# Waits that pace the indirect transfers of a routed expert layer

## What was changed

Three waits are added or moved, all in GpSimd's program. A sending of the first half waits until the exponentials of the heads before the current one are done. A sending of the second half waits for 11 + at // 3 finished slot tiles instead of 8 + at // 3, `at` from 0 to 31. Each collected tile of the first half waits for 25 + t finished slot tiles (`COMBINE` is 27). Nothing else moves.

```diff
@@ attention_phase, gpsimd, step
                     if route and sent(b, h) < sent(b, h + 1) <= 2 * HALF:
+                        pool.wait_ge(s["exp"], b * NH + h)
                         route.scatter(pool, 0, sent(b, h) // 2, sent(b, h) % 2)
@@ sparse_phase, gpsimd, gather
                 for t in range(HALF):
+                    if u == 0:
+                        pool.wait_ge(s["down"], COMBINE - 2 + t)
                     finished(pool, s["cm"], u * HALF + t - GY)
@@ sparse_phase, gpsimd
             for at in range(2 * HALF):
-                pool.wait_ge(s["down"], 8 + at // 3)
+                pool.wait_ge(s["down"], 11 + at // 3)
                 route.scatter(pool, 1, at // 2, at % 2)
```

## What the kernel has to compute

```python
x = x + _L1_attn_a_ref(_layernorm(x), ...)   # causal, 16 heads of 8
x = x + _L1_ffn_ref(_layernorm(x), ...)
x = x + _L1_attn_b_ref(_layernorm(x), ...)   # not causal, q and k normed
x = x + _L1_ffn_ref(_layernorm(x), ...)

def _L1_ffn_ref(x, gamma, beta, Wr, br, W1, b1, W2, b2):
    E, K = 8, 2
    xn = (x - mu) * rsqrt(var + LN_EPS) * gamma + beta
    scores, idx = top_k(softmax(xn @ Wr + br), K)
    full = [relu(xn @ W1[e] + b1[e]) @ W2[e] + b2[e] for e in range(E)]
    c = [relu(b1[e]) @ W2[e] + b2[e] for e in range(E)]
    output = sum_k scores_k * (full[idx_k] - c[idx_k] + sum(c))
    return x + output
```

## Where the time went without the edit

| | |
|---|---|
| median of 3 runs | 2225.45 us (2223.03 to 2235.94) |
| profiled execution | 2224.46 us, span 2222.8 us |
| PE busy | 1788.2 us (80%) |
| DVE busy | 1300.7 us (59%) |
| ACT busy | 1148.9 us (52%) |
| POOL busy | 1102.7 us (50%) |
| sendings, POOL L2405 | 64 + 64, 0.97 us of POOL each |
| collecting in the expert phase, POOL L2500 | 96, 0.945 us of POOL each |

### Its profile

One profiled execution on the slowest core, in us unless ns is written; L12 is line 12 of the kernel. 1 busy time (PEld: TensorE's weight loads), 2 busy tenths in 40 slices (PEclk: granted clock), 3 DMA queues, 4 the chain that ended last, 5 costly groups with the idle time before them and its releaser, 6 DMA issues. The chain is left out here.

```text
span 2222.8 us, 42512 instructions
## 1 busy us (share of the span) xinstructions
PE 1788.2 (80%) x14694; PEld 1228.1 (55%) x14694; DVE 1300.7 (59%) x3786; ACT 1148.9 (52%) x2665; POOL 1102.7 (50%) x1925
## 2 busy tenths in 40 slices
PE   3989999796858888785999887999568888879990
PEld 2678888674423334342555545888324443468880
DVE  3478888645735555574777862423287888634232
ACT  2356666643536677452566554444246774654440
POOL 3155665633544554254666584333466554525325
PEclk9999999997968999796899998999678996889995
DMA  6570000000000000000000003667110000147662
GB/s 141 91 239 1 1 1 1 1 1 1 1 0 1 2 1 1 1 1 0 2 2 2 2 31 99 201 184 218 39 27 13 2 2 5 36 133 207 200 188 81
DMA packets 101030, 120.17 MB, mean 54 GB/s; under 512 B 13794, under 2 KB 81875, under 8 KB 100692
## 3 DMA queue, kind: packets, MB, share of 16 engines
q1 hardware_dynamic: 92628, 100.68, 16.4%
q0 software_dynamic: 8192, 16.79, 2.6%
HBM read 86.72 MB, written 30.70 MB: 53 GB/s over the span
## 5 line engine op out<-in xcount | busy, mean ns | idle before, releaser
L2049 ACT ACTIVATE a2prob<-PS 128x512 f32<-128x512 f32 x256 | 144.1, 601 | 89.9 <-PE PS L1818 89.9
L1586 DVE TENSOR_REDUCE a2mx<-PS 128x4 f32<-128x1024 f32 x128 | 156.0, 1219 | 42.5 <-PE PS L1794 41.4
L2500 POOL DMA_INDIRECT gy<-rows_out,pos x96 | 90.7, 945 | 151.8 <-DMA rows_out<-m1byo 61.1
L2049 ACT ACTIVATE a1prob<-PS 128x384 f32<-128x384 f32 x256 | 116.4, 490 | 74.1 <-PE PS L1818 72.6
L2052 ACT ACTIVATE a0prob<-PS 128x1024 f32<-128x1024 f32 x128 | 127.4, 1027 | 52.5 <-PE PS L1818 51.9
L1586 DVE TENSOR_REDUCE a1mx<-PS 128x6 f32<-128x768 f32 x128 | 122.1, 954 | 55.4 <-PE PS L1801 54.5
L1411 POOL TENSOR_SCALAR_AFFINE_SELECT a1prob<-a1prob 128x256 f32<-128x256 f32 x256 | 97.6, 410 | 87.2 <-ACT a1prob L2049 86.4
L2531 DVE TENSOR_SCALAR m1bhid<-PS,m1bwr 128x256 f32<-128x256 f32 x92 | 40.3, 480 | 129.6 <-PE PS L2628 129.6
L2531 DVE TENSOR_SCALAR m1ahid<-PS,m1awr 128x256 f32<-128x256 f32 x92 | 40.3, 480 | 127.2 <-PE PS L2628 127.0
L81 PE MATMUL PS<-identb,parts 128*128 128x128 bf16 x1024 | 83.6, 233 | 28.4 <-DVE parts L1601 12.9
L81 PEld LDWEIGHTS PS<-identb,parts 128*128 128x128 bf16 x1024 | 67.2, 104 | 47.7 <-issue 36.3
(11 more groups left out here) (531 smaller groups left out, 5150.6 us busy)
## 6 DMA issues: line engine op xcount, KB each, us to landing
m1awr<-in_wtab SPq DMA_DIRECT2D x46, 514.0 KB, 3.8
m1bwr<-in_wtab SPq DMA_DIRECT2D x46, 514.0 KB, 3.9
cv_im<-turned SPq DMA_DIRECT2D x48, 129.0 KB, 4.3
rows_in<-la_blank SPq DMA_DIRECT2D x46, 128.0 KB, 2.3
m1axin<-rows_in SPq DMA_DIRECT2D x46, 128.0 KB, 3.8
rows_out<-m1ayo SPq DMA_DIRECT2D x46, 128.0 KB, 1.9
m1bxin<-rows_in SPq DMA_DIRECT2D x46, 128.0 KB, 3.9
rows_out<-m1byo SPq DMA_DIRECT2D x46, 128.0 KB, 1.9
```

The costliest lines, as they stand in the source:

```text
L1586: v.tensor_reduce(mx[:, 2 * j:2 * j + 2, :], MB[:, :, 0:SEG * seg_len].rearrange("p h (s n) -> p h s n", n=seg_len), AX.X, ALU.max).then_i ...
L2049: act.activation(prob[:, h % RING, 0:n_prob], SB[(b * NH + h) % NSB][:, 0:n_prob], ACT.Exp, scale=scale).then_inc(s["exp"], 1)
L2500: pool.indirect_dma_start(gy[:, (u * HALF + t) % GY, k, :], None, ys[u], bass.IndirectOffsetOnAxis(ap=pos[:, u, k, t:t + 1], axis=0))\
```

## Forecast, written ahead of the run

The prediction took TensorE as the bound where the change acts. It summed 2225.4 us before, 9.6 us of expert-phase stalls and 1 us in the last attention to 2236 us, range 2224 to 2247 us.

## Measured

Run time went up by 0.55%.

| | before | after |
|---|---|---|
| median of 29 runs | 2226.07 us (2210.54 to 2237.68) | 2237.36 us (2223.68 to 2250.34) |
| ratio | | 1.0055, 95% interval 1.0035 to 1.0074 |
| profiled execution | 2224.46 us | 2236.61 us, span 2234.9 us |
| idle of POOL ahead of the sendings `rows_in<-m1bn` (page, part 5) | 61.5 us | 101.3 us |

A forecast was written before the change was run, and what follows sets the result against it.

The forecast's parts named there:

- The late sendings: Expert phase, run twice: the last two sendings delay slot tile 23's load, stalling TensorE 4.8 us each time, 9.6 us added.
- the landings: Expert phase, after the last two sendings: their rows land in 1.9 us, then slot tile 23's load takes 3.9 us.
- its slow side: At the expert-phase stalls: they may lower TensorE's granted clock for some tiles, giving 2248 us.
- The wait in the last attention: Can hold GpSimd a head, about 1.3 us, before key preparation at two batches; much off the path, counted 1 us.
- The causal attention: Its mask work already waits for a later exponential, so the new wait there is empty.
- The wait ahead of collected tiles: Costs nothing: a tile is combined about two slot tiles after the wait opens; its gathers need some 5 us.
- The other side: Bursts of sendings slow transfers or engines more than shown, and rows land faster, so the stall is under 4.8 us: 2221 us.

## Afterwards

### Why the prediction was right, and what in it was not

The forecast was 2236 us, in a range of 2224 to 2247 us; the kernel took 2237.36 us against 2226.07 us before, ratio 1.0055. The total was right, and of its two causes one was named and priced. The other had been put at 1 us. That the sum of 10.6 us came so near to 12.2 us is in part luck: one term was too high and the other too low.

**The late sendings: right mechanism, the stall sized too high and the clock left out.** The forecast said that the last two of 32 sendings, held until 21 slot tiles are finished, bring the rows of slot tile 23 4.8 us too late, once in each expert phase, 9.6 us in all. In the changed kernel's last expert phase TensorE waits 2.54 us for them. Over the six stalls of three traces (the changed kernel's, with the sendings of that half moved and nothing else, and with just the last two held back) the interval between two slot tiles grows from 5.45 to between 8.1 and 8.5 us, so 2.7 to 3.0 us a phase. The mis-sized terms are the landings: the sending's rows were taken as landed 1.9 us after it, and it was 1.3 us; the load was taken as 3.9 us, a median over all 46 loads of rows, and this one, issued with no weights load just ahead of it, took 2.2 us. Part came back by a term that the sum lacked and that the forecast named only as its slow side, at 2248 us: behind the stall TensorE's granted clock can drop, and in the changed kernel the next interval was longer by 3.9 us in the first phase and 1.5 us in the last. It did not drop behind the two stalls of 2.44 us with only the last two sendings late. With just those two sendings held back the kernel took 2223.96 us, ratio 1.0042 (1.0023 to 1.0062); with all sendings of that half moved and nothing else, 2224.68 us, 1.0030 (1.0014 to 1.0046). That is 6.6 to 9.3 us on 2213.91 us. With the wait one slot tile earlier (10 for 11) the intervals were 5.45 us again and the stall was gone: a threshold, not a slope.

**The wait in the last attention: the step that failed.** The forecast gave it 1 us, since it could hold GpSimd by a head at most and much of that lay off the path. Its hold of the key preparation was as small as said, 0.8 us, and that in one batch and not two, but its cost was not. With the waits in the attentions and ahead of the collecting kept, and the sendings of the second half put back to their old wait, the kernel took 2225.17 us against 2213.91 us, ratio 1.0039 (1.0019 to 1.0058), though no expert phase stalled. The end of the last attention, from the third last reciprocal root of its q and k norms to its last turned output, took 111.5 us in three of the four traces with the delay and 108.5 us in the fourth, and 101.9 to 103.5 us in the four without it: 7.7 us more by the means (110.8 and 103.1 us). Applying the wait only to batches 12 and 13, where key preparation stands behind the sendings, brings the 111.5 us; applying it only to batches 14 and 15 leaves 103.5 us and a ratio of 0.9989 (0.9964 to 1.0015). In the time, though, the early part alone gave 1.0017 (0.9989 to 1.0045), 3.8 us, which does not exclude zero. The traces as wholes say about the same as the stretch: from the causal attention's first exponential to the end, the three with the delay and without a stall took 1168.5 to 1172.1 us, the two with neither 1161.9 and 1166.3 us.

**How 0.8 us became 8 us.** Lined up at that root, the kernel before and the one with the wait in batches 12 and 13 alone start every operation of TensorE, ScalarE and VectorE within 0.03 us of each other for 50 us, though the sendings of batch 12 go out up to 2.1 us later by then; so moving these sendings changes nothing by itself. (For those of batch 13 no run separates it.) Then the held sending delays the preparation of the last keys on GpSimd by 0.8 us, a gap of TensorE moves from 1.49 us in one place to 2.11 us in another 3.6 us later, and behind it the granted clock differs. In the stretch that holds the gaps the clock was higher with the wait (0.91 against 0.72 over 18 us), and in the two that follow, 48 us, lower: 0.64 and 0.59 against 0.89 and 0.80. In 30 of these 48 us it was 0.50, the level of 1.2 GHz, in the changed kernel, with TensorE busy for 27.2 of the 30 us, against 0.79, 0.87 and 0.98 before. The work is the same. The low clock came in four of four traces with the delay and in none of four without. Whether the missing gap, the new one or both decide it, and why the chip kept the clock low for so long with TensorE mostly busy, stays open: no run separated that.

**A collision that the forecast did not see.** In the four traces without the delay a VectorE operation of 0.23 us takes 1.73 to 1.75 us in batch 13 and ends 0.1 us behind GpSimd's product; in the four with it, it takes 0.23 us. So the wait does remove a collision, and the kernel is none the better, since the key preparation arrives later instead. The Trainium skill, in "SBUF — State Buffer", section "SBUF: two separate sides", states that a VectorE operation with two inputs in SBUF and a GpSimd operation that reads SBUF lock a shared pair of ports against each other: whichever starts first has the pair for the whole instruction, and the other fully blocks. The trace agrees in part: the operation has two inputs there and ends within 0.1 us of GpSimd's. But it starts 0.56 us before that product, during a sending, and beside a sending alone the same operation takes 0.23 us. Why it did not finish ahead of the product no run here shows.

**The rest was right.** The causal attention kept its sendings' pace, as its mask work waits for a later exponential. The wait ahead of collected tiles, forecast to cost nothing, has no run of its own; with it and without a stall the expert phases took 197 and 202 us, against 197 to 201 and 200 to 201 us in the kernels without either, so a microsecond in the last phase is not excluded. From the last row tile taken to the end it is 60.1 us in all traces. The other side, 2221 us by sendings that collide less, did not come.

**Main cause.** The 12.2 us have two parts, as far as the traces tell of like size: 6.6 to 9.3 us by the last two sendings of each expert phase, whose rows come 2.4 to 2.8 us after TensorE wants them, and 5 to 8 us of longer stretch in the last batches of the last attention, where a sending held by the new wait delays GpSimd's key preparation by 0.8 us and TensorE's clock is halved for some 30 us. The ratio of 1.0039 with the attention's and the collecting waits and that of 1.0030 or 1.0042 for the late sendings add to 1.007 to 1.008, while the joint one is 1.0055 with 1.0074 as its upper bound. With the 1.0017 of the wait in batches 12 and 13 alone they add to 1.005 to 1.006. The first part is shown in time and in the traces, the second in the traces, and its size in time only within these bounds.

### What to carry to other kernels

Before delaying a producer, work out the latest time at which the last of its group may go out (here slot tile 20, not 21) from the consumer's place in its queue, and price the stall of a later one with the latency of a transfer that has nothing ahead of it in its queue, not with the median of a busy phase. A wait placed in one engine's program holds all that stands behind it: it seems better placed behind the preparation that others wait for, which no run here tried. And "off the path by a microsecond" is no price where moved gaps of TensorE can go with another clock. When a total comes out right, check its terms; two errors had met here.

### What the runs showed of the hardware

- TensorE's granted clock fell from 1.00 to 0.56 over the 3.9 us behind a gap of 2.54 us in the changed kernel, and did not fall behind one of 2.44 us in the same place with only two sendings late: the same 16 matmuls took 3.53 us and 1.95 us. The length of the gap alone does not decide it: elsewhere in the changed kernel one of 2.41 us, ended at 1493.07 us, was followed by a clock of 0.56 over 3.9 us.
- A delay of 0.8 us on another engine went with another granted clock of TensorE over 48 us, in every trace alike: 0.59 to 0.64 and 0.59 to 0.62 in its two parts in the four with it, 0.89 to 0.91 and 0.80 to 0.85 in the four without.
- A VectorE operation with two inputs in SBUF took 1.74 us beside a sending and GpSimd's next product, and 0.23 us beside a sending alone.
- A load of 128 KB with no weights load just ahead of it was there after 2.2 us, against a median of 3.9 us over all 46; an indirect DMA of 128 rows let the wait on it pass 1.3 us after its end on GpSimd.
